# Weight splits moved behind the rotations, two key cosines moved to VectorE, and output chunks turned a round earlier

**Trace summary.** How to read it: one execution, slowest core, us unless ns; L and a number is a source line. 1 busy time by engine, 2 the same in 40 slices (tenths; PEclk the granted TensorE clock), 3 DMA queues, 4 the chain that set the end, 5 groups by cost and what they waited for, 6 DMA issues and landing times.

```text
span 302.4 us, 7476 instructions; the slowest of 8 cores (299.5 to 302.4 us)
## 1 busy us (share of the span) xinstructions
PE 254.4 (84%) x3021; PEld 185.0 (61%) x3021; DVE 202.0 (67%) x469; ACT 172.0 (57%) x323; POOL 173.0 (57%) x156
## 2 busy tenths in 40 slices
PE   7699988997498765877988887997899999999970
PEld 2245656573335353655766666686648889999960
DVE  3666395359476755899999998555365965555545
ACT  1266954462203364799889886746107466666640
POOL 1425659992300079999997972777022466655561
PEclk9799999999759997799999997999999999999997
DMA  7895750595400000000000000454000000000001
GB/s 151 238 175 152 130 183 23 91 153 178 139 2 0 0 4 0 2 0 2 3 2 2 2 3 2 141 150 133 2 0 1 2 2 1 2 2 3 0 2 35
DMA packets 7474, 15.99 MB, mean 53 GB/s; under 512 B 2032, under 2 KB 4240, under 8 KB 7184
## 3 DMA queue, kind: packets, MB, share of 16 engines
q1 hardware_dynamic: 6576, 11.21, 13.1%
q0 software_dynamic: 432, 3.93, 7.8%
q10 hardware_dynamic: 432, 0.37, 0.5%
HBM read 19.18 MB, written 0.26 MB: 64 GB/s over the span
## 4 chain that ended last, share of the span: by engine, by line
PE 51%; DVE 23%; ACT 11%; issue 7%; POOL 5%; DMA 1%; POOLq 0%; DVEq 0%; ACTq 0%
PE ps L726 46%; DVE mxw L1518 5%; DVE region L1526 3%; ACT ps L656 2%; ACT region L655 2%; DVE bst L1249 1%; DMA x<-in_x 1%; DVE ve L1502 1%; PE ps L1030 1%; POOL region L476 1%; POOL rstd L353 1%; PE ps L1098 1%; DVE region L1476 1%; PE ps L1129 1%; DVE region L1427 1%
## 5 line engine op out<-in xcount | busy, mean ns | idle before, releaser
L726 PE MATMUL ps<-region 128*128 128x256 bf16 (+7 forms) x428 | 52.8, 287 | 5.9 <-DVE mxw L1518 4.0
L476 POOL TENSOR_TENSOR region<-stage,region 128x512 bf16<-128x512 f32 x32 | 36.9, 1158 | 32.1 <-ACT region L711 32.0
L726 PE MATMUL ps<-xh,gu_b 128*128 128x256 bf16 x384 | 46.7, 273 | 0.0
L726 PE MATMUL ps<-masks_b,ident_b 128*128 128x512 bf16 (+2 forms) x167 | 43.0, 369 | 2.6 <-DVE mv L1252 1.9
L1617 DVE TENSOR_TENSOR stage<-region,ps 128x256 f32<-128x256 f32 x64 | 26.2, 419 | 24.9 <-ACT region L717 24.8
L726 PEld LDWEIGHTS ps<-xh,gu_b 128*128 128x128 bf16 x384 | 36.4, 98 | 3.7
L726 PEld LDWEIGHTS ps<-region 64*128 64x128 bf16 (+3 forms) x428 | 25.6, 97 | 19.1 <-DVE mxw L1518 5.8
L717 ACT ACTIVATE region<-ps 128x256 f32<-128x256 f32 x64 | 23.8, 383 | 18.0 <-PE ps L726 17.9
L726 PEld LDWEIGHTS ps<-masks_b,ident_b 128*128 128x128 bf16 x167 | 16.1, 103 | 23.7 <-issue 8.9
L1518 DVE TENSOR_REDUCE mxw<-ps 128x2 bf16<-128x1024 f32 (+3 forms) x32 | 25.6, 823 | 4.5 <-PE ps L726 4.4
L1327 DVE TENSOR_REDUCE mxb<-ps 128x2 bf16<-128x512 f32 (+1 forms) x28 | 18.2, 686 | 15.0 <-PE ps L726 14.7
(11 more groups left out here) (204 smaller groups left out, 499.6 us busy)
## 6 DMA issues: line engine op xcount, KB each, us to landing
gu_b<-in_gu POOLq DMA_DIRECT2D x1, 2048.0 KB, 17.3
first_w<-in_gu SPq DMA_DIRECT2D x4, 512.0 KB, 3.6
stage<-in_gu SPq DMA_DIRECT2D x4, 512.0 KB, 3.9
down_b<-in_down POOLq DMA_DIRECT2D x1, 1024.0 KB, 14.1
stage<-in_down SPq DMA_DIRECT2D x2, 512.0 KB, 10.6
first_w<-in_down SPq DMA_DIRECT2D x2, 512.0 KB, 5.1
stage<-in_wqkv SPq DMA_DIRECT2D x2, 512.0 KB, 5.3
wqkv_b<-in_wqkv POOLq DMA_DIRECT2D x1, 768.0 KB, 9.0
```

The lines of the kernel that those rows point to most:

```text
L476: pool.tensor_tensor(h1[:, n % 4, 1, :], h1f[:, n % 4, :], h1[:, n % 4, 0, :], ALU.subtract)\
L726: return pe.matmul(o, l, r, start=start, stop=stop, skip_group_check=True)
```

**Timings so far.**

| | us |
|---|---|
| profiled execution, its time | 304.23 |
| its span | 302.4 |
| spans of the eight cores | 299.5 to 302.4 |
| busy: PE, DVE, POOL, ACT | 254.4, 202.0, 173.0, 172.0 |
| share of the chain that ended last: PE, DVE, ACT, issue, POOL | 51%, 23%, 11%, 7%, 5% |
| DVE busy in 147.70 to 158.40, one round of the second attention | 10.54 of 10.70 |
| granted clock in 118 to 127, in 179.9 to 194, in the rounds between | 0.66, 0.88, 1.00 |
| end of the last rotation on POOL | 183.05 |
| the eight `gu` splits on POOL, from and to | 188.82, 211.80 |
| turning of the last pair's maxima (L1098), start | 200.42 |
| one turning of an output chunk (L1129) in 195 to 216 | 0.60 |

**Computes.**

```python
x = x + ln(L0_attn(ln(x)));  x = x + ln(L0_ffn(ln(x)))      # x: 512 x 128 for each core
x = x + ln(L1_attn(ln(x)));  x = x + ln(L1_ffn(ln(x)))

# L0_attn: a windowed attention and a remote one, mixed by a gate for each head
gate = sigmoid(local @ gl_w + remote_h @ gr_w)
mixed = gate * local + (1.0 - gate) * remote_h
return mixed @ out_w + out_b

# L1_attn: 16 heads of 64, causal
q, k, v = split(x @ wqkv.T)                                  # wqkv: 3072 x 128
q, k = rope(rmsnorm(q, q_norm_w)), rope(rmsnorm(k, k_norm_w))  # x1*cos - x2*sin, x1*sin + x2*cos
out = softmax(causal(q @ k.T * 64 ** -0.5)) @ v
return out.reshape(512, 1024) @ wo.T

# L1_ffn: 8 experts of 512, the best 2 of each token
gate, up = split(x @ gate_up_w[e].T)
expert = (up * gelu(gate)) @ down_w[e].T                      # weighted by the router, summed over e
```

**Modification.**

- The order of the chunks becomes `wqkv`, `down`, `gu`. The three `wqkv` splits stand early; the four `down` splits, two of which ran beside or just ahead of the gates, follow the last rotation, ahead of the eight `gu` splits. The cast of `down`'s high part is issued later.
- The cosines of the key are done on VectorE for pairs 0 and 1 (`FIRST = 2`), on GpSimd for the others as before.
- The ring of turned chunks has six buffers in place of three. Chunks 0 to 2 are turned in round 5, the others in rounds 6 to 9; the products with `wo` have places of their own, apart from the turnings.

```diff
+FIRST = 2
-OUT_AT = {(6, 0): (0,), (6, 1): (1,), (6, 2): (2,), (6, 3): (3,), (6, 4): (4,), (7, 2): (5,), (9, 4): (6, 7)}
-TAKE_AT = {(6, 0): (0,), (6, 1): (1,), (6, 2): (2, 3), (7, 0): (4,), (7, 2): (5,), (8, 0): (6, 7)}
+TURN_AT = {(5, 2): (0,), (5, 4): (1,), (5, 5): (2,), (6, 1): (3,), (6, 5): (4,), (7, 3): (5,), (8, 5): (6,), (9, 5): (7,)}
+SUM_AT = {(6, 2): (0,), (6, 4): (1,), (6, 5): (2,), (7, 1): (3,), (7, 3): (4,), (7, 5): (5,), (9, 5): (6,)}
+TAKE_AT = {(5, 1): (0,), (5, 2): (1,), (6, 0): (2,), (6, 1): (3,), (7, 0): (4,), (7, 2): (5,), (8, 0): (6, 7)}
+AO_RING = 6
-EARLY_CHUNKS = 3
         def staged_chunk(k):
...
-            pool.dma_start(down_b[:, 0, :], ins["down"]).then_inc(high_loaded["down"], 16)
+            pool.dma_start(wqkv_b[:, 0, :], ins["wqkv1"]).then_inc(high_loaded["wqkv"], 16)
             mask_keys(1)
             mask_keys(2)
-            pool.dma_start(wqkv_b[:, 0, :], ins["wqkv1"]).then_inc(high_loaded["wqkv"], 16)
-            for k in range(EARLY_CHUNKS):
+            for k in range(QKV_CHUNKS):
                 split_chunk(k)
...
             rope_tables()
-            for k in range(EARLY_CHUNKS, DOWN_CHUNKS + QKV_CHUNKS):
-                split_chunk(k)
+            pool.dma_start(down_b[:, 0, :], ins["down"]).then_inc(high_loaded["down"], 16)
...
-                if a:
-                    if p:
-                        pool.wait_ge(b_zn, n - 1)
+                if a and p >= FIRST:
+                    pool.wait_ge(b_zn, n - 1)
                     pool.tensor_tensor(heads_of(rot1[1]), src, csq[:, 1, 0].unsqueeze(2).to_broadcast([P, T, 2, HD1]),
                                        ALU.mult)
...
+                elif p < FIRST:
+                    pool.wait_ge(b_c1, p + 1)
...
-            for k in range(DOWN_CHUNKS + QKV_CHUNKS, CHUNKS):
+            for k in range(QKV_CHUNKS, CHUNKS):
                 split_chunk(k)
...
-            pe.wait_ge(split, DOWN_CHUNKS + QKV_CHUNKS)
+            pe.wait_ge(split, QKV_CHUNKS)
...
             def chunk_beside(s, part):
-                for k in OUT_AT.get((s, part), ()):
-                    if k:
-                        output(k - 1).then_inc(out_ps, 1)
+                for k in SUM_AT.get((s, part), ()):
+                    output(k).then_inc(out_ps, 1)
+                for k in TURN_AT.get((s, part), ()):
                     turn_chunk(k)
...
-                chunk_beside(s, 0)
                 for p in now:
                     columns(p, 0)
-                    chunk_beside(s, 1)
+                chunk_beside(s, 1)
                 for p in rows:
                     rows1(p, 0)
+                chunk_beside(s, 2)
                 for p in new:
                     project(p, 0)
                 for p in now:
                     columns(p, 1)
-                    chunk_beside(s, 2)
+                chunk_beside(s, 3)
                 for p in rows:
                     rows1(p, 1)
-                    chunk_beside(s, 3)
+                chunk_beside(s, 4)
...
                     columns(p, 2)
-                chunk_beside(s, 4)
+                chunk_beside(s, 5)
...
-            def cosines(p):
+            def cosines(p, a):
+                n = 2 * p + a
...
                 if p:
-                    dve.wait_ge(b_zn, 2 * p - 1)
+                    dve.wait_ge(b_zn, n - 1)
...
                 for p in ahead:
-                    cosines(p)
+                    cosines(p, 0)
...
                 for p in new:
                     low_part(p, 0)
+                for p in ahead:
+                    if p < FIRST:
+                        cosines(p, 1)
```

More of the change, by code:

```diff
@@ L193, in build @@
         aoT = [region[:, 10752 + 512 * r:11264 + 512 * r] for r in range(3)]
+        aoT += [region2[:, 6656:7168], stage[:, 1, 0:512], stage[:, 1, 512:1024]]
         hT1 = stage[:, 0:2, :].rearrange("p r n -> p (r n)")
@@ L238, in build @@
             mixT_ps mixT_ready y_ps h_ps h_ready h0_hi h0_lo
-            pj b_copied b_sq b_t1 b_t2 b_red b_ln b_rinv b_z b_zn b_tr b_hi b_lo
+            pj b_copied b_sq b_t1 b_c1 b_t2 b_red b_ln b_rinv b_z b_zn b_tr b_hi b_lo
             v1_hi v1_lo v1_ones sr1 mx1_done nm_ps nm_ready sc1 e1 lo1 pv1
@@ L250, in build @@
          mix_ready, mixT_ps, mixT_ready, y_ps, h_ps, h_ready, h0_hi, h0_lo,
-         pj, b_copied, b_sq, b_t1, b_t2, b_red, b_ln, b_rinv, b_z, b_zn, b_tr, b_hi, b_lo,
+         pj, b_copied, b_sq, b_t1, b_c1, b_t2, b_red, b_ln, b_rinv, b_z, b_zn, b_tr, b_hi, b_lo,
          v1_hi, v1_lo, v1_ones, sr1, mx1_done, nm_ps, nm_ready, sc1, e1, lo1, pv1,
@@ L279, in staged_chunk @@
         def staged_chunk(k):
-            if k < DOWN_CHUNKS:
+            if k < QKV_CHUNKS:
                 q = slice(1024 * k, 1024 * k + 1024)
+                return "wqkv", ins["wqkv1"][:, q], wqkv_b[:, 0, q], wqkv_b[:, 1, q]
+            if k < QKV_CHUNKS + DOWN_CHUNKS:
+                q = slice(1024 * (k - QKV_CHUNKS), 1024 * (k - QKV_CHUNKS) + 1024)
                 return "down", ins["down"][:, q], down_b[:, 0, q], down_b[:, 1, q]
-            if k < DOWN_CHUNKS + QKV_CHUNKS:
-                q = slice(1024 * (k - DOWN_CHUNKS), 1024 * (k - DOWN_CHUNKS) + 1024)
-                return "wqkv", ins["wqkv1"][:, q], wqkv_b[:, 0, q], wqkv_b[:, 1, q]
             e = k - QKV_CHUNKS - DOWN_CHUNKS
@@ L659, in take_chunk @@
                 act.wait_ge(aoT_ps, k + 1)
-                if k >= 3:
-                    act.wait_ge(out_ps, k - 2)
-                act.copy(aoT[k % 3], bank(6)).then_inc(aoT_ready, 1)
+                if k >= AO_RING:
+                    act.wait_ge(out_ps, k - AO_RING + 1)
+                act.copy(aoT[k % AO_RING], bank(6)).then_inc(aoT_ready, 1)
             def take_beside(p, part):
@@ L987, in _ @@
             keep_clock_up(3, 6, ident_b, masks_b[:, 0:512])
-            pe.wait_ge(split, DOWN_CHUNKS + QKV_CHUNKS)
+            pe.wait_ge(split, QKV_CHUNKS)
             pe.wait_ge(xnT_ready, 3)
             def tile_taken(p, a):
-                if a:
+                if a and p < FIRST:
+                    pe.wait_ge(b_c1, p + 1)
+                elif a:
                     pe.wait_ge(b_copied, 2 * p + 2)
@@ L1137, in output @@
                 for t in range(T):
-                    last = mm(ps[:, 7, t * P:(t + 1) * P], aoT[k % 3][:, t * P:(t + 1) * P],
+                    last = mm(ps[:, 7, t * P:(t + 1) * P], aoT[k % AO_RING][:, t * P:(t + 1) * P],
                               c["wo1"][:, k * P:(k + 1) * P], start=k == 0 and t == 0, stop=k == PAIRS - 1)
@@ L1486, in heads_of @@
                 return a.rearrange("p (t h d) -> p t h d", t=T, h=2)
-            def cosines(p):
-                dve.wait_ge(b_copied, 2 * p + 1)
-                dve.wait_ge(b_sq, 2 * p + 1)
+            def cosines(p, a):
+                n = 2 * p + a
+                dve.wait_ge(b_copied, n + 1)
+                dve.wait_ge(b_sq, n + 1)
                 if p:
-                    dve.wait_ge(b_zn, 2 * p - 1)
-                dve.tensor_tensor(heads_of(rot1[0]), heads_of(bank(tile_bank(p, 0))),
-                                  csq[:, 0, 0].unsqueeze(2).to_broadcast([P, T, 2, HD1]), ALU.mult).then_inc(b_t1, 1)
+                    dve.wait_ge(b_zn, n - 1)
+                dve.tensor_tensor(heads_of(rot1[a]), heads_of(bank(tile_bank(p, a))),
+                                  csq[:, a, 0].unsqueeze(2).to_broadcast([P, T, 2, HD1]), ALU.mult).then_inc((b_t1, b_c1)[a], 1)
             def sum_squares(p, a):
```

**Forecast.** Limits: VectorE's serial chain at the gates, GpSimd at the last attention's first pairs, TensorE in round 6. Gains 3.2 + 1.0 + 2.2 = 6.4 us off 305.17 give about 298.8, likeliest 298.5; range 295.0 to 301.5.

**Effect.** Run time went down by 1.4%.

| | before | with the change |
|---|---|---|
| time, median of 4 runs, us | 305.42 | 301.02 |
| ratio to before, with its 95% interval | | 0.986 (0.983 to 0.989) |
| the profiled execution, its time, us | 304.23 | 300.56 |
| spans of the eight cores, us | 299.5 to 302.4 | 291.9 to 298.8 |

The change is 1.4% faster: 4.4 us, where 6.7 were forecast (305.17 - 298.5). The last output product of the second attention, however, came 10.8 us earlier. In some executions the cores of one die or both ran at a lower granted clock and the time was some per cent longer, in one of the four of each kernel here; the ratios, and all times of the experiments, are of the others, whose medians here are 305.17 and 300.79. The next table gives the medians over the eight cores of one profiled execution of each kernel. *Turning* is a transposition on TensorE.

A forecast was written before the change was run, and what follows sets the result against it.

The forecast's parts named there:

- The likeliest case: Whole kernel: faster by over 2%, time 298.5 us, a little better than the sum's 298.8; chance 0.58.
- the case named as the strongest against it: Norm's root: load-paced splits end after 219, the root waits, round 6 gives nothing, 301 us; within 2%, chance 0.40.
- four terms: Gates 3.2 us, key cosines 1.0, round 6 3.7 and perhaps 1 more, less what twelve late splits take back.
- The gates: First attention's gates: without splits beside them, VectorE's lines 1427 and 1430 fall to 0.29 and 0.2, giving 3.2 us.
- The key cosines: Last attention's first pairs: taking them off GpSimd, the slowest engine there at 1.27 us a pair, gives 1.0 us.
- Round 6: TensorE-limited last attention: three turnings and one product move away, waits go; 3.7 us, perhaps 1 more from the clock.
- What the late splits take back: GpSimd behind the last rotation: twelve splits delay the norm's root, so of round 6's 4.2 us some 2 are kept.
- the nothing that was forecast: Very last output products: no gain, since the earlier turning of chunk six delays the last values.
- Its own central count: GpSimd's twelve splits from 183.0 end near 218.3, 216 at best; root came at 219.65, wanted at about 215.5.

**Why the prediction came near with two of its steps mis-sized.**

The prediction was 298.5 us in a range of 295.0 to 301.5; measured were 301.02, 1.4% faster. The sign and the range held. The likeliest case, over 2%, did not come true; what came is the case named as the strongest against it, in which the late splits, paced by their loads, hold the norm's root back and the earlier round 6 gives nothing. The 301 put on that case agrees with the measured time partly by luck, since it counted neither the further 4.2 us at the gates nor the clock that was lost behind the root. The forecast rested on four terms, and errors of opposite sign in the first and the last of them nearly cancelled, without which the range would not have held.

**The main cause.** The kernel's second attention ends 10.8 us earlier (216.85 to 206.07 us in the median of the cores), but the norm behind it needs a root from GpSimd, and that stands behind twelve weight splits in GpSimd's queue instead of eight. From the last product to the root it took 5.84 us in place of 1.59, and the expert stage after it took 0.7 to 3.8 us longer, since TensorE had run out of fillers (products that nobody uses, issued to keep it busy) in that wait and its granted clock fell. With the four splits of `down` and their loads left out of the changed kernel, its low part set to zero and nothing else altered, the time was 294.25 us: 6.5 us faster than the changed kernel (300.79) and 10.3 faster than the kernel before (304.59 beside it). The wait of the root and the fall of the clock were gone with them.

**The gates: forecast 3.2 us, measured 7.4.** The forecast took two operations of VectorE that were stretched while GpSimd's splits ran (2.10 and 1.65 us) back to 0.29 and 0.2; they came to 0.29 and 0.17. Those were the pair of core 1: on each core two operations of the gates were stretched, together by 3.3 to 3.8 us, and on every core one more that was not counted, a first one at 65 to 67 us that took 0.66 in place of 0.20. With all of them back the gates ended 4.1 us earlier. The splits beside the gates on core 1 were the last two of `wqkv` (73.39 to 77.76), not splits of `down`, as the list of changes has it: with `wqkv` first in the order all its splits end by 38.2 us. With that order alone, and nothing else of the change, no operation of the gates was stretched and the gates came as early (73.96).

The step that was missing is what VectorE's delay did to TensorE. It had idled 4.8 us for the gates, its granted clock fell to 0.57 of full speed for the next 12 us, to its lower level of 1.2 GHz for most of them, and the products ahead of the norm's turning, mere filling among them, ran at that pace: 11.2 us from the gates' turning to the norm's, and 7.9 after. Filling products put into that idle time in the kernel before, with the stretched operations left as they were, brought the 11.2 down to 7.9 on every core, so these 3.3 us are the clock alone; the time fell by 2.6 us by the ratio. On core 1 some 1.1 of them passed before VectorE could begin the norm's statistics (3.58 us after the gates' turning; 2.52 on core 3 after the change), and 2.3 between the norm's result and its turning, which stood behind the fillers. They don't come every time: of the 32 cores in the profiles of the four kernels that have `wqkv`'s splits early, 16 took 7.9 us at a granted clock of 1.00, five 8.4 at 0.80, and eleven 9.9 to 10.0 at 0.66. In the changed kernel it was one core of eight that took 9.9. And 0.5 us came back at once: the cores that took 7.9 needed 17.8 us for the next stretch, the others 17.3. The Trainium skill says in "TensorE: Matmul & The Clock Gate", section "What's actually happening", that the engine's low clock is its default state and that activity releases it; the run with the filling products agrees.

That the stretched operations were waiting for GpSimd, as the prediction said, is borne out by their ends: the first split ended at 73.39 + 2.25 = 75.64 and the operation beside it at 75.79. Between the two a reduction of one input ran in its usual 0.29 us while a split was under way; both operations that waited there read two inputs from SBUF. The Trainium skill, "SBUF — State Buffer", section "Who interferes with whom", has just this pair, a VectorE instruction with two SBUF inputs and a GpSimd instruction that reads SBUF, as one that contends, and under "SBUF: two separate sides" it says that whichever starts first keeps the shared pair of ports for the whole instruction while the other blocks. The trace agrees: the operation ended 0.15 us after the split. Two inputs were not needed for a wait, though: on core 2 a `TENSOR_SCALAR` with one input tensor took 1.75 us in place of 0.17, until 0.03 us after the end of its split (72.46 + 2.43 = 74.89).

**The key cosines: forecast 1.0, measured 0.4 in the median.** From the first sine part to pair 1's maxima four cores took 24.3 to 24.7 us, 1.3 less than the 26.0 before, and four took 26.4 to 26.5. From 14 to 24 us after that first sine part the granted clock was 0.93 to 1.00 on the four quick cores and 0.71 or 0.72 on the slow ones; in the changed kernel without the splits of `down`, and in the one with more fillers behind the last product, the cores divide in the same way, at 0.93 to 0.95 and at 0.71 to 0.75. With the order of the splits alone, and so the old cosines, all eight took 26.1 at 0.92 to 0.95. At a like clock, then, the cosines gave 1.3 us, and where the clock dipped it took them back. Why it dips on some cores stays open: it was not varied at that place.

**Round 6: forecast 3.7, perhaps 4.7, measured 3.6.** The mechanism was right, the split between its parts was not. From pair 6's maxima to pair 7's it took 10.81 us in place of 14.61, the round ahead gave back 0.3, and from pair 7 to the last product it was 0.1 less, about the nothing that was forecast. Part of it was the clock again: before, a core with a granted clock of 0.85 in 186 to 196 us took 14.9, one with 1.00 took 13.4; after, all eight took 10.8 to 11.1 at 1.00. So at the full clock the moved turnings and products gave 2.6 us, not 3.7, and in the median 1.2 of the 3.8 us is the clock, which the forecast put at 1 and on top.

**What the late splits take back: forecast about 2 us, measured 6.2.** The step that failed is how much of the gain behind the rotations the splits let through. Twelve were put at 35.3 us from the end of the rotations; on the eight cores they took 35.3 to 37.9, 36.9 in the median. On the slowest core it was 36.0 (177.14 to 213.12): twelve times 2.13 us of work, and 10.4 of waiting for loads, 0.6 to 1.6 us ahead of each split from the third on. Before, the root came 35.0 to 36.6 us after the rotations' end, 36.3 in the median, and with the change 35.3 to 37.9, 36.9 in the median. So of the 3.6 us of round 6 nothing was kept, where the prediction kept 2.2. Its own central count, splits ending at 218.3 and a root that had come at 219.65, left only 1.4. And the second half of the loss was not in the sum: the clock that fell behind the wait, 2.0 us in the median. With 18 more filling products there, and the wait as long as ever, the time went from 0.986 to 0.980 of the kernel before. And the kernel before with the order of the splits alone, without the cosines and without the earlier output chunks, took 300.02 us: it has all that the full change gains, though its attention ends 5.0 us later.

**What to carry to other kernels.**

Work that is moved into the tail of an engine's queue needs a deadline: find the first instruction behind it in the same queue that someone waits for, and count from the point where the moved work can start; a gain that lies behind that point is kept only up to the slack that is left.
Look at what TensorE does in every wait that a change shortens or lengthens: here a wait of 4.8 us cost 3.3 us more behind it, a new one cost up to 3.8, and filling products that were sized for one wait no longer fitted when it grew.

**What was not expected of the hardware.**

- The filling products themselves were the larger part of the price at the gates: 15 of them took 5.94 us, most of it at the low clock and in the queue ahead of real work, and the norm's turning behind them started 2.3 us later than it would have; 12 took 2.76 at the full clock.
- The length of the idle time did not by itself say what it would cost. Behind the late root one core idled 5.36 us and its expert stage took 78.1 us; another idled 3.35 and took 80.3. At the gates some 1.2 us of idle time cost nothing on 16 of 32 cores and 0.5 to 2.1 us on the others.
